# Statistics of two tiles in one interleaved read, in an attention and mixture-of-experts kernel

## The chip, the cores and the metric

One Trainium2 chip, all eight cores, each with a program of its own half sequence. The time is device microseconds of the slowest core; the median of several runs counts. Engines: TensorE (PE; its weight loads are PEld), VectorE (DVE), ScalarE (ACT), GpSimd (POOL), SyncE (SP).

## The reference

Shapes: x is (4, 1024, 128) in float32; 16 experts of width 64, 8 of them chosen per token, and a shared one.

```python
x = L0_attn_x
x = x + attn(_layernorm(x, axis=-1), W1, b1_, W2, b2_)
x = x + ffn(_layernorm(x, axis=-1), gate_w, w_gate, w_up, w_down, sw_gate, sw_up, sw_down)

def _layernorm(x, axis=-1, eps=1e-05):
    m = jnp.mean(x, axis=axis, keepdims=True)
    v = jnp.var(x, axis=axis, keepdims=True)
    return (x - m) / jnp.sqrt(v + eps)

def attn(x, W1, b1_, W2, b2_):
    h = jnp.tanh(jnp.einsum('btd,ed->bte', x, W1) + b1_)
    s = jnp.einsum('bte,oe->bto', h, W2) + b2_
    e = jnp.exp(s - jnp.max(s, axis=1, keepdims=True))
    return jnp.cumsum(e * x, axis=1) / jnp.cumsum(e, axis=1)

def ffn(x, ...):
    # cosine logits against gate_w, sigmoid, the best 8 of 16, normalized to sum 1;
    # silu(x w_gate) * (x w_up) w_down of the chosen experts, weighted, plus the shared one
    ...
```

## The kernel before

A core takes the 1,024 tokens of one sequence in eight tiles of 128 tokens (tokens on partitions, 128 features along the row), in four pieces of two tiles; its own 512 tokens are the last four tiles. Each engine's program is written out by hand in one order, and engines wait for each other by semaphores, so an instruction that waits holds all that stand behind it on its engine.

**First normalization** (all eight tiles). The pieces of x are loaded by four transfers, two issued by SyncE and two by ScalarE. VectorE computes for each tile a statistics operation (`spread_of`, L385) over the 128 features. It leaves six numbers per token: count, mean and sum of squared deviations of the even elements, and the same of the odd ones. An aggregation (`joined`, L391) makes mean and variance of the tile from them (mv1). `plus_eps` (L396) adds eps to both variances of a piece. GpSimd raises them to the power -0.5 (rstd, L328). For pieces 0 and 1 VectorE computes shift = -mean * rstd (L401) and ScalarE normalizes (xn, L223); pieces 2 and 3 are normalized by VectorE itself (`scaled`, L438). VectorE's order in this stage: statistics 0, 1, aggregations of piece 0, statistics 2, var_eps 0, statistics 3, aggregations 1, var_eps 1, shift 0, statistics 4, 5, shift 1, aggregations 2, statistics 6, var_eps 2, statistics 7, aggregations 3, var_eps 3, then `scaled` and `turned` (L444), the copies of the transposed pieces.

TensorE first runs 14 keep-warm matmuls (L656, on a constant tile; nobody reads them), then transposes xn piece by piece (`turn_xn`, L667), multiplies by W1 (`hidden`, L672) and forms the scores (L678). Then come maximum, exponential, prefix sums by a scan along the transposed tokens (num_t, L500), and transposes back.

**Second normalization** (the four own tiles). VectorE's `attend` (L509) makes att = numerator / denominator + x for each tile; its order is att 0, att 1, statistics 0, 1, att 2, aggregations of pair 0, att 3, var_eps 0, statistics 2, 3, aggregations of pair 1, var_eps 1. GpSimd makes the two rstd (L351) and VectorE xf = (att - mean) * rstd for a pair (`normalize2`, L526), the reciprocal of the variances between them. TensorE meanwhile runs 7 keep-warm matmuls (WARM_ATT), adds att to the result's banks (L740), runs one more keep-warm matmul (WARM_NORM), and then `turn_xf` for both pairs (L747). ScalarE copies and rounds the transposed pairs (xft_hi, L273), VectorE takes the remainder (xft_lo, L547). TensorE's next work in its order is the first expert products with xft_hi (L762, L763), then logits (L755, L756) and low parts (L766). From there the route (top 8), the gate and up products, the shares (L579) and the down products (L831, L832, L835) follow; GpSimd makes low halves of operands.

The norm of xf, which the cosine logits need, comes from the variance: norm2 (L564) = 4 * D * variance * inv_var.

Of the kernel before, what the change touches and what calls it, by code (L numbers as in the profile page):

```python
# [21 lines left out]
GU_PARTS = 4  # L22
PART_W = PAIRS * CHUNK_W // GU_PARTS
EPS = 1e-5
NORM_EPS = 1e-12


# [8 lines left out]
def attention_moe_kernel(nc: bass.Bass, x, small, gate_w, pair_select, gate_up, down_w, out):  # L36
# [3 lines left out]
    ALU = mybir.AluOpType  # L40
# [4 lines left out]
    with ctx:  # L45
        def sb(name, shape, dt=f32):
            return ctx.enter_context(nc.sbuf_tensor(name, shape, dt))

        def word(ap):
# [38 lines left out]


        xin = sb("xin", [P, 2 * TILES, D])  # L90
        bn1 = sb("bn1", [P, 2 * TILES, 6])
        mv1 = sb("mv1", [P, 2 * TILES, 2])
        var_eps1 = sb("var_eps1", [P, 2 * TILES])
        rstd1 = sb("rstd1", [P, 2 * TILES])
        shift1 = sb("shift1", [P, 2 * TILES])
        xn = sb("xn", [P, 2 * TILES, D])
# [12 lines left out]
        att = sb("att", [P, TILES, D])  # L109


        bn2 = sb("bn2", [P, TILES, 6])
        mv2 = sb("mv2", [P, TILES, 2])
        var_eps2 = sb("var_eps2", [P, TILES])
        rstd2 = sb("rstd2", [P, TILES])
        inv_var = sb("inv_var", [P, TILES])
        norm2 = sb("norm2", [P, TILES])
        norm2_floor = sb("norm2_floor", [P, TILES])
        half_inv = sb("half_inv", [P, TILES])
        xf = sb("xf", [P, TILES, D])  # L120
# [42 lines left out]

        names = """w1_in columns_in gate_w_in select_in gu_in_a gu_in_b dn_in
            minus_half_set ones_set zeros_set warm_set pool_ones_set ident_set upto_set negated
            stats1_dve stats1_joint stats1_set rstd1_set shift1_set xn_act xn_dve xnt_ps xnt_act xnt_dve hid_ps hid_set
            score_ps low_set top_ps neg_top_dve neg_top_set weight_set prefix_set sums_dve sums_set xw_set prefix_ps xwt_ps
            den_ps inv_den_set num_set num_ps att_set
            stats2_dve stats2_joint stats2_set rstd2_set norm2_dve norm2_set half_inv_set xf_set xft_ps xft_hi_set xft_lo_set
            gw_dve gw_n2_set gw_inv_set gw_diag_set gwt_ps gwt_dve gwt_set select_set  # L170
            gu_hi_set gu_lo_set dn_hi_set dn_lo_set select_zero comb_zero
            logit_ps half_dve half_logit_set tanh_set route_dve comb_set comb_ps comb_t_set
# [2 lines left out]
        s = {n: ctx.enter_context(nc.semaphore(n)) for n in names}  # L175
        x_loaded = [ctx.enter_context(nc.semaphore(f"x_loaded{k}")) for k in range(PIECES)]
# [200 lines left out]
        def _(dve):  # L377
# [2 lines left out]
            nc.vector.memset(ones[:], 1.0).then_inc(s["ones_set"], 1)  # L380
            nc.vector.memset(zeros[:], 0.0).then_inc(s["zeros_set"], 1)

            def spread_of(src, bn, t, done):

                nc.vector.bn_stats(bn[:, t, :], src[:, t, :]).then_inc(s[done], 1)  # L385

            def joined(bn, mv, ts, done, joint):

                for t in ts:
                    dve.wait_ge(s[done], t + 1)  # L390
                    last = nc.vector.bn_aggr(mv[:, t, :], bn[:, t, :])  # L391
                last.then_inc(s[joint], 1)

            def plus_eps(mv, var_eps, ts, k, joint, ready):
                dve.wait_ge(s[joint], k + 1)
                nc.vector.tensor_scalar(var_eps[:, ts.start:ts.stop], mv[:, ts.start:ts.stop, 1], EPS, None,  # L396
                                        ALU.add).then_inc(s[ready], 1)

            def shift(k):
                dve.wait_ge(s["rstd1_set"], k + 1)  # L400
                nc.vector.scalar_tensor_tensor(out=shift1[:, tiles_of(k)], in0=mv1[:, tiles_of(k), 0], scalar=-1.0,  # L401
                                               in1=rstd1[:, tiles_of(k)], op0=ALU.mult,
                                               op1=ALU.mult).then_inc(s["shift1_set"], 1)

            def joined1(k):
                joined(bn1, mv1, piece_tiles(k), "stats1_dve", "stats1_joint")

            def plus_eps1(k):
                plus_eps(mv1, var_eps1, piece_tiles(k), k, "stats1_joint", "stats1_set")


            dve.wait_ge(x_loaded[0], 16)
            spread_of(xin, bn1, 0, "stats1_dve")
            spread_of(xin, bn1, 1, "stats1_dve")
            joined1(0)
            dve.wait_ge(x_loaded[1], 16)
            spread_of(xin, bn1, 2, "stats1_dve")
            plus_eps1(0)
            spread_of(xin, bn1, 3, "stats1_dve")
            joined1(1)  # L420
            plus_eps1(1)
            shift(0)
            dve.wait_ge(x_loaded[2], 16)
            spread_of(xin, bn1, 4, "stats1_dve")
            spread_of(xin, bn1, 5, "stats1_dve")
            shift(1)
            joined1(2)
            dve.wait_ge(x_loaded[3], 16)
            spread_of(xin, bn1, 6, "stats1_dve")
            plus_eps1(2)  # L430
            spread_of(xin, bn1, 7, "stats1_dve")
            joined1(3)
            plus_eps1(3)

            def scaled(k):
                dve.wait_ge(s["rstd1_set"], k + 1)
                for t in piece_tiles(k):
                    last = nc.vector.tensor_scalar(xn[:, t, :], xin[:, t, :], mv1[:, t, 0:1], rstd1[:, t:t + 1],  # L438
                                                   ALU.subtract, ALU.mult)
# [68 lines left out]
            def attend(t):  # L508
                nc.vector.scalar_tensor_tensor(  # L509
                    out=att[:, t, :], in0=ps_num[t // PIECE_TILES][:, tile(t % PIECE_TILES)], scalar=inv_den[:, t:t + 1],  # L510
                    in1=xin[:, TILES + t, :], op0=ALU.mult, op1=ALU.add).then_inc(s["att_set"], 1)

            def spread2(t):
                dve.wait_ge(s["att_set"], t + 1)
                spread_of(att, bn2, t, "stats2_dve")

            def joined2(p):
                joined(bn2, mv2, piece_tiles(p), "stats2_dve", "stats2_joint")

            def plus_eps2(p):  # L520
                plus_eps(mv2, var_eps2, piece_tiles(p), p, "stats2_joint", "stats2_set")

            def normalize2(p):
                dve.wait_ge(s["rstd2_set"], p + 1)
                for t in piece_tiles(p):
                    last = nc.vector.tensor_scalar(xf[:, t, :], att[:, t, :], mv2[:, t, 0:1], rstd2[:, t:t + 1],  # L526
                                                   ALU.subtract, ALU.mult)
                last.then_inc(s["xf_set"], 1)

            dve.wait_ge(s["num_ps"], 1)  # L530
            attend(0)
            attend(1)
            spread2(0)
            spread2(1)
            dve.wait_ge(s["num_ps"], 2)
            attend(2)
            joined2(0)
            attend(3)
            plus_eps2(0)
            spread2(2)  # L540
            spread2(3)
            joined2(1)
            plus_eps2(1)
            def input_low(p):

                dve.wait_ge(s["xft_hi_set"], p + 1)
                nc.vector.tensor_tensor(xft_lo[:, piece(p)], ps_xft[p][:, 0:PW], word(xft_hi[:, piece(p)]),  # L547
                                        ALU.subtract).then_inc(s["xft_lo_set"], 1)

            normalize2(0)  # L550
            dve.wait_ge(s["stats2_set"], 2)
            nc.vector.reciprocal(inv_var[:], var_eps2[:]).then_inc(s["norm2_dve"], 1)
# [8 lines left out]
            input_low(0)  # L561

            dve.wait_ge(s["norm2_dve"], 1)
            nc.vector.scalar_tensor_tensor(out=norm2[:], in0=mv2[:, :, 1], scalar=4.0 * D, in1=inv_var[:],  # L564
                                           op0=ALU.mult, op1=ALU.mult).then_inc(s["norm2_dve"], 1)
            dve.wait_ge(s["norm2_dve"], 2)
            nc.vector.tensor_scalar(norm2_floor[:], norm2[:], 4 * NORM_EPS ** 2, None,
                                    ALU.max).then_inc(s["norm2_set"], 1)
# [28 lines left out]
            for t in range(TILES):  # L597
                last = nc.vector.max(best[:, t, :], tanh_half[:, t, :])
# [4 lines left out]
            for t in range(TILES):  # L603
                last = nc.vector.match_replace(struck[:, t, :], best[:, t, :], tanh_half[:, t, :], -2.0)
# [330 lines left out]
```

## Time and profile before

| | |
|---|---|
| Time, median of 3 runs | 48.41 us (48.39 to 48.61) |
| The profiled execution | 48.61 us; span of its slowest core, core 4, 46.6 us |
| Spans of cores 0 to 7 | 46.1, 46.1, 46.3, 46.5, 46.6, 46.3, 46.0, 45.7 us |
| TensorE, matmuls | 41.2 us busy, 89% |
| VectorE | 30.8 us busy, 66%, 119 instructions |
| GpSimd | 27.3 us busy, 59% |
| ScalarE | 23.1 us busy, 50% |
| Granted TensorE clock, core 4 | 1.000 |

The span runs from a core's first to its last instruction; the time holds some 2 us more around it. A share of the span says how much an engine works, not whether the end waits for it: that is read from the chain of work that ended last, and stage by stage.

### The profile page before, as it was taken

The page shows a single profiled execution, that of the slowest core. Times are in us where ns is not written, and L with a number is a line of the kernel's source. Part 1 is how long each engine was busy: PE and PEld are TensorE (multiplying, and loading weights), DVE is VectorE, ACT ScalarE, POOL GpSimd, SP SyncE. Part 2 cuts the span into 40 slices and gives each one's busy share as a digit, 9 for nine tenths or more (in the row PEclk, how much of TensorE's full clock was granted, in tenths as well). Part 3 has the DMA queues.
Part 4 walks back from the last instruction along what each step waited for, and adds up shares of the span by engine and source line. Part 5 has one row for each costly group of instructions (what it writes and reads, how often), then busy time and mean ns, then how long its engine had stood idle before and what let it go on. Part 6 is the DMA issues. An engine that isn't in the chain of part 4 may idle for free.

```text
span 46.5 us, 755 instructions; the slowest of 8 cores (45.7 to 46.6 us)
## 1 busy us (share of the span) xinstructions
PE 41.2 (89%) x232; PEld 30.6 (66%) x232; DVE 30.8 (66%) x119; ACT 23.1 (50%) x46; POOL 27.3 (59%) x36
## 2 busy tenths in 40 slices
PE   0999997799998899996999999999999999999500
PEld 0333233479954767584999778867898889899300
DVE  2206778759347899999627999899951965476300
ACT  0075098644607999503308759358803939233200
POOL 4950748201920799290670059999999999990000
PEclk9999999999999999999999999999999999999999
DMA  0297799996100000000000000000000000000060
GB/s 0 61 258 115 176 303 287 271 343 225 56 0 0 0 0 0 7 0 0 14 0 0 0 0 0 0 0 0 0 0 0 0 0 0 14 0 0 1 218 7
DMA packets 1667, 2.74 MB, mean 59 GB/s; under 512 B 336, under 2 KB 1248, under 8 KB 1664
## 3 DMA queue, kind: packets, MB, share of 16 engines
q1 hardware_dynamic: 1056, 2.29, 18.5%
q10 hardware_dynamic: 608, 0.40, 2.8%
q8 instruction: 2, 0.03, 0.2%
q14 instruction: 1, 0.01, 0.0%
HBM read 2.44 MB, written 0.26 MB: 58 GB/s over the span
## 4 chain that ended last, share of the span: by engine, by line
PE 77%; DVE 13%; issue 2%; ACT 1%
PE bank L656 14%; PE bank L766 9%; PE bank L762 9%; PE bank L763 9%; PE bank L672 5%; PE bank L835 4%; PE bank L809 4%; PE bank L831 4%; PE bank L832 4%; PE bank L678 4%; DVE xf L526 3%; PE bank L708 2%; DVE att L509 2%; PE bank L667 2%; DVE bn L385 2%
## 5 line engine op out<-in xcount | busy, mean ns | idle before, releaser
L656 PE MATMUL bank<-warm 128*128 128x512 bf16 x32 | 10.9, 478 | 1.1 <-DVE warm L379 1.1
L373 POOL TENSOR_TENSOR h_lo<-hfull,h_hi 128x512 fp32r<-128x512 f32 x7 | 8.8, 1293 | 0.1
L339 POOL TENSOR_TENSOR gu_lo<-gu,gu_hi 128x256 fp32r<-128x256 f32 (+1 forms) x9 | 6.1, 701 | 2.3 <-DVE xw L475 2.3
L762 PE MATMUL bank<-xft_hi,gu_hi 128*128 128x512 f32 (+1 forms) x20 | 7.4, 374 | 0.0
L656 PEld LDWEIGHTS bank<-warm 128*128 128x128 bf16 x32 | 3.7, 121 | 5.4 <-issue 3.4
L763 PE MATMUL bank<-xft_hi,gu_lo 128*128 128x512 f32 (+1 forms) x20 | 7.1, 361 | 0.0
L766 PE MATMUL bank<-xft_lo,gu_hi 128*128 128x512 f32 (+1 forms) x20 | 7.0, 366 | 0.0
L277 ACT ACTIVATE silu<-bank 128x512 f32<-128x512 f32 x8 | 4.7, 594 | 3.1 <-PE bank L766 3.0
L579 DVE TENSOR_TENSOR hfull<-prod,bank 128x512 f32<-128x512 f32 x7 | 4.7, 684 | 2.2 <-PE bank L809 2.2
L281 ACT CAST h_hi<-hfull 128x512 fp32r<-128x512 f32 x7 | 4.2, 617 | 2.0 <-DVE hfull L579 1.9
L574 DVE TENSOR_TENSOR prod<-silu,bank 128x512 f32<-128x512 f32 x7 | 4.8, 684 | 0.1
L361 POOL TENSOR_TENSOR dn_lo<-dn,dn_hi 128x640 fp32r<-128x640 f32 (+1 forms) x2 | 2.8, 1436 | 3.1 <-DVE comb_hl L619 3.1
L328 POOL TENSOR_TENSOR rstd<-var_eps,minus_half 128x2 f32<-128x2 f32 x4 | 2.7, 702 | 2.8 <-DVE var_eps L396 2.8
L831 PE MATMUL bank<-h_hi,dn_hi 128*128 128x256 f32 x16 | 4.2, 282 | 0.0
L832 PE MATMUL bank<-h_hi,dn_lo 128*128 128x256 f32 x16 | 4.2, 281 | 0.0
L763 PEld LDWEIGHTS bank<-xft_hi,gu_lo 128*128 128x128 f32 x20 | 3.8, 188 | 0.5
L766 PEld LDWEIGHTS bank<-xft_lo,gu_hi 128*128 128x128 f32 x20 | 3.6, 189 | 0.6
L762 PEld LDWEIGHTS bank<-xft_hi,gu_hi 128*128 128x128 f32 x20 | 3.8, 188 | 0.3
L385 DVE BATCH_NORM_STATS2 bn<-xin 128x6 f32<-128x128 f32 x8 | 2.0, 279 | 2.6 <-DMA xin<-x 2.6
L835 PE MATMUL bank<-h_lo,dn_hi 128*128 128x256 f32 x16 | 3.6, 287 | 0.0
L672 PE MATMUL bank<-xnt,w1t 128*128 128x256 f32 x8 | 2.6, 409 | 0.6 <-ACT xnt L228 0.3
L831 PEld LDWEIGHTS bank<-h_hi,dn_hi 128*128 128x128 f32 x16 | 3.0, 188 | 0.1
(123 smaller groups left out, 80.7 us busy)
## 6 DMA issues: line engine op xcount, KB each, us to landing
gu<-gate_up SPq DMA_DIRECT2D x1, 576.0 KB, 8.4
dn<-down_w SPq DMA_DIRECT2D x1, 576.0 KB, 9.8
gu<-gate_up SPq DMA_DIRECT2D x1, 512.0 KB, 7.5
xin<-x ACTq DMA_DIRECT2D x2, 128.0 KB, 4.1
xin<-x SPq DMA_DIRECT2D x2, 128.0 KB, 3.9
select_f<-pair_select SPq DMA_DIRECT2D x1, 128.0 KB, 9.6
out_t<-result_t ACTq DMA_DIRECT2D x1, 128.0 KB, 2.0
out_t<-result_t SPq DMA_DIRECT2D x1, 128.0 KB, 2.0
```

Source lines behind the costliest of these rows:

```text
L277: nc.scalar.activation(silu[c][:], ps_gate[c % 2][:], ACT.Silu).then_inc(s["silu_set"], 1)
L339: nc.gpsimd.tensor_tensor(gu_lo[:, cols], gu[:, cols], word(gu_hi[:, cols]), ALU.subtract).then_inc(s["gu_lo_set"], 1)
L373: nc.gpsimd.tensor_tensor(h_lo[c][:], hfull[c][:], word(h_hi[c][:]), ALU.subtract).then_inc(s["h_lo_pool"], 1)
L574: nc.vector.tensor_tensor(prod[c][:], silu[c][:], ps_up[c % 2][:], ALU.mult).then_inc(s["prod_set"], 1)
L656: mm(bank[free][:], warm[:], warm[:].unsqueeze(1).broadcast_to([P, TILES, P]), start=True, stop=True)
L672: mm(ps_hid[k][:, 0:PW], w1t[:], xnt[:, piece(k)], start=True, stop=True).then_inc(s["hid_ps"], 1)
L762: mm(out_[:, tokens], gu_hi[:, cols], xft_hi[:, tokens], start=True, stop=False)
L763: mm(out_[:, tokens], gu_lo[:, cols], xft_hi[:, tokens], start=False, stop=False)
L766: return mm(out_[:, tokens], gu_hi[:, first:first + P], xft_lo[:, tokens], start=False, stop=True)
L831: mm(ps_y[p][:, 0:PW], dn_hi[:, cols], h_hi[c][:, piece(p)], start=False, stop=False)
L832: mm(ps_y[p][:, 0:PW], dn_lo[:, cols], h_hi[c][:, piece(p)], start=False, stop=False)
L835: return mm(ps_y[p][:, 0:PW], dn_hi[:, c * D:(c + 1) * D], h_lo[c][:, piece(p)], start=False, stop=c == LAST)
```

## The change

One statistics operation now reads the two tiles of a piece alternately: feature 0 of the first tile, feature 0 of the second, feature 1 of the first, and so on, 256 elements in all. Its even elements are then the first tile and its odd ones the second, so that the six numbers are count, mean and sum of squared deviations of either tile. The aggregations and mv1, mv2 are gone. `plus_eps` multiplies the sum of squares by 1/D and adds eps in one instruction. Mean and sum are read from bn1 and bn2 in their places. In the first stage VectorE's order becomes spread1(0), plus_eps1(0), spread1(1), plus_eps1(1), shift 0, spread1(2), shift 1, plus_eps1(2), spread1(3), plus_eps1(3); in the second the pair's statistics wait for both att tiles, and plus_eps2(0) stands ahead of att 3.

```diff
-            def spread_of(src, bn, t, done):
-
-                nc.vector.bn_stats(bn[:, t, :], src[:, t, :]).then_inc(s[done], 1)
-
-            def joined(bn, mv, ts, done, joint):
-
-                for t in ts:
-                    dve.wait_ge(s[done], t + 1)
-                    last = nc.vector.bn_aggr(mv[:, t, :], bn[:, t, :])
-                last.then_inc(s[joint], 1)
-
-            def plus_eps(mv, var_eps, ts, k, joint, ready):
-                dve.wait_ge(s[joint], k + 1)
-                nc.vector.tensor_scalar(var_eps[:, ts.start:ts.stop], mv[:, ts.start:ts.stop, 1], EPS, None,
+            def spread_of(src, bn, k, done):
+
+                nc.vector.bn_stats(bn[:, tiles_of(k), :].rearrange("p t s -> p (t s)"),
+                                   src[:, tiles_of(k), :].rearrange("p t d -> p d t")).then_inc(s[done], 1)
+
+            def plus_eps(bn, var_eps, k, done, ready):
+                dve.wait_ge(s[done], k + 1)
+                nc.vector.tensor_scalar(var_eps[:, tiles_of(k)], bn[:, tiles_of(k), SQUARES], 1.0 / D, EPS, ALU.mult,
                                         ALU.add).then_inc(s[ready], 1)
...
+            def spread1(k):
+                dve.wait_ge(x_loaded[k], 16)
+                spread_of(xin, bn1, k, "spread1_set")
...
-            dve.wait_ge(x_loaded[0], 16)
-            spread_of(xin, bn1, 0, "stats1_dve")
-            spread_of(xin, bn1, 1, "stats1_dve")
-            joined1(0)
-            dve.wait_ge(x_loaded[1], 16)
-            spread_of(xin, bn1, 2, "stats1_dve")
+            spread1(0)
             plus_eps1(0)
-            spread_of(xin, bn1, 3, "stats1_dve")
-            joined1(1)
+            spread1(1)
             plus_eps1(1)
             shift(0)
-            dve.wait_ge(x_loaded[2], 16)
-            spread_of(xin, bn1, 4, "stats1_dve")
-            spread_of(xin, bn1, 5, "stats1_dve")
+            spread1(2)
             shift(1)
-            joined1(2)
-            dve.wait_ge(x_loaded[3], 16)
-            spread_of(xin, bn1, 6, "stats1_dve")
             plus_eps1(2)
-            spread_of(xin, bn1, 7, "stats1_dve")
-            joined1(3)
+            spread1(3)
             plus_eps1(3)
...
+            def spread2(p):
+                dve.wait_ge(s["att_set"], PIECE_TILES * (p + 1))
+                spread_of(att, bn2, p, "spread2_set")
...
             attend(0)
             attend(1)
             spread2(0)
-            spread2(1)
             dve.wait_ge(s["num_ps"], 2)
             attend(2)
-            joined2(0)
+            plus_eps2(0)
             attend(3)
-            plus_eps2(0)
-            spread2(2)
-            spread2(3)
-            joined2(1)
+            spread2(1)
             plus_eps2(1)
...
-            nc.vector.scalar_tensor_tensor(out=norm2[:], in0=mv2[:, :, 1], scalar=4.0 * D, in1=inv_var[:],
+            nc.vector.scalar_tensor_tensor(out=norm2[:], in0=bn2[:, :, SQUARES], scalar=4.0, in1=inv_var[:],
                                            op0=ALU.mult, op1=ALU.mult).then_inc(s["norm2_dve"], 1)
```

## Rows read from the trace of the kernel before

**Rows 1.** Spans and granted clock of the cores: core 4 and die 0

```profile
core 4: 46.6 us, clock 1.000
...
die 0 (median of its cores): 46.2 us, clock 1.000
```

**Rows 2.** Chain that ended last, core 4: start us, us, what

```profile
21.66 0.44 PE bank L747 x2
...
43.55 0.13 PE bank L835
```

**Rows 3.** Busy us (instructions) of each engine in one stretch, core 4

```profile
core 4: us, PE busy (x) PEld busy (x) DVE busy (x) ACT busy (x) POOL busy (x), PEclk, DMA share, GB/s
21.66:28.00 6.34, 6.34 (x43) 5.75 (x44) 4.59 (x29) 2.85 (x8) 2.41 (x3) 1.00 0.01 3
```

**Rows 4.** VectorE groups by shape, core 4: statistics of att, aggregations

```profile
L391 DVE BATCH_NORM_AGGREGATE mv<-bn 128x2 f32<-128x6 f32 x12 | 1.7, 169 | 0.0
...
L385 DVE BATCH_NORM_STATS2 bn<-att 128x6 f32<-128x128 f32 x4 | 0.9, 278 | 0.0
```

**Rows 5.** VectorE groups by shape, core 4: nearest rows for the price

```profile
L475 DVE TENSOR_TENSOR xw<-xn,weight 128x256 f32<-128x256 f32 x2 | 0.8, 422 | 0.3 <-ACT weight L256 0.3
...
L500 DVE TENSOR_TENSOR_SCAN num_t<-zeros,prefix,bank 128x256 f32<-128x256 f32 x1 | 0.7, 748 | 0.0
...
L468 DVE TENSOR_REDUCE neg_top<-bank 128x1 f32<-128x128 f32 x1 | 0.3, 293 | 0.6 <-PE bank L702 0.6
...
L590 DVE TENSOR_REDUCE cosine<-bank 128x64 f32<-128x128 f32 x1 | 0.3, 291 | 1.1 <-PE bank L756 1.1
...
L453 DVE TENSOR_TENSOR gw_sq<-gw 16x128 f32<-16x128 f32 x1 | 0.3, 270 | 0.0
```

**Rows 6.** Instructions in time, VectorE, core 4: start us, us, what [idle before]

```profile
17.66 0.61 DVE L509 SCALAR_TENSOR_TENSOR att<-bank,inv_den,xin 128x128 f32<-128x128 f32 x2
...
18.98 0.32 DVE L509 SCALAR_TENSOR_TENSOR att<-bank,inv_den,xin 128x128 f32<-128x128 f32 x1
...
19.22 0.16 DVE L396 TENSOR_SCALAR var_eps<-mv 128x2 f32<-128x2 f32 x1
...
19.29 0.48 DVE L385 BATCH_NORM_STATS2 bn<-att 128x6 f32<-128x128 f32 x2
...
20.02 0.17 DVE L396 TENSOR_SCALAR var_eps<-mv 128x2 f32<-128x2 f32 x1
...
20.19 0.60 DVE L526 TENSOR_SCALAR xf<-att,mv,rstd 128x128 f32<-128x128 f32 x2
...
21.00 0.60 DVE L526 TENSOR_SCALAR xf<-att,mv,rstd 128x128 f32<-128x128 f32 x2
```

**Rows 7.** Instructions in time, GpSimd, core 4: the first rstd

```profile
19.45 0.70 POOL L351 TENSOR_TENSOR rstd<-var_eps,minus_half 128x2 f32<-128x2 f32 x1 [0.84 <-DVE var_eps L396]
```

**Rows 8.** Instructions in time, TensorE and ScalarE, core 4, 20.6 to 21.9 us

```profile
20.64 0.38 PE L656 MATMUL bank<-warm 128*128 128x512 bf16 x1
...
20.85 0.32 PE L747 MATMUL bank<-ident,xf 128*128 128x128 f32 x1
...
21.32 0.37 ACT L273 CAST xft_hi<-bank 128x256 fp32r<-128x256 f32 x1 [2.06 <-PE bank L747]
...
21.83 0.19 PEld L762 LDWEIGHTS bank<-xft_hi,gu_hi 128*128 128x128 f32 x1
```

**Rows 9.** Instructions in time, VectorE and TensorE, core 4, first stage

```profile
6.41 0.49 DVE L385 BATCH_NORM_STATS2 bn<-xin 128x6 f32<-128x128 f32 x2 [1.14 <-DMA xin<-x]
...
6.81 0.14 DVE L401 SCALAR_TENSOR_TENSOR shift<-mv,rstd 128x2 f32<-128x2 f32 x1
...
6.82 0.27 PE L667 MATMUL bank<-ident,xn 128*128 128x128 f32 x1
```

**Rows 10.** Instructions in time, VectorE and TensorE, core 2, first stage

```profile
3.66 0.49 DVE L385 BATCH_NORM_STATS2 bn<-xin 128x6 f32<-128x128 f32 x2 [2.17 <-DMA xin<-x]
...
4.46 0.15 DVE L396 TENSOR_SCALAR var_eps<-mv 128x2 f32<-128x2 f32 x1
...
6.73 0.30 PE L667 MATMUL bank<-ident,xn 128*128 128x128 f32 x1 [1.05 <-ACT xn L223]
```

More of the change, by code:

```diff
@@ L24 @@
 EPS = 1e-5
+MEAN, SQUARES = 1, 2
 NORM_EPS = 1e-12
@@ L90, in attention_moe_kernel @@
         xin = sb("xin", [P, 2 * TILES, D])
-        bn1 = sb("bn1", [P, 2 * TILES, 6])
-        mv1 = sb("mv1", [P, 2 * TILES, 2])
+        bn1 = sb("bn1", [P, 2 * TILES, 3])
         var_eps1 = sb("var_eps1", [P, 2 * TILES])
@@ L109, in attention_moe_kernel @@
         att = sb("att", [P, TILES, D])
-        bn2 = sb("bn2", [P, TILES, 6])
-        mv2 = sb("mv2", [P, TILES, 2])
+        bn2 = sb("bn2", [P, TILES, 3])
         var_eps2 = sb("var_eps2", [P, TILES])
@@ L165, in attention_moe_kernel @@
             minus_half_set ones_set zeros_set warm_set pool_ones_set ident_set upto_set negated
-            stats1_dve stats1_joint stats1_set rstd1_set shift1_set xn_act xn_dve xnt_ps xnt_act xnt_dve hid_ps hid_set
+            spread1_set stats1_set rstd1_set shift1_set xn_act xn_dve xnt_ps xnt_act xnt_dve hid_ps hid_set
             score_ps low_set top_ps neg_top_dve neg_top_set weight_set prefix_set sums_dve sums_set xw_set prefix_ps xwt_ps
             den_ps inv_den_set num_set num_ps att_set
-            stats2_dve stats2_joint stats2_set rstd2_set norm2_dve norm2_set half_inv_set xf_set xft_ps xft_hi_set xft_lo_set
+            spread2_set stats2_set rstd2_set norm2_dve norm2_set half_inv_set xf_set xft_ps xft_hi_set xft_lo_set
             gw_dve gw_n2_set gw_inv_set gw_diag_set gwt_ps gwt_dve gwt_set select_set
@@ L400, in shift @@
                 dve.wait_ge(s["rstd1_set"], k + 1)
-                nc.vector.scalar_tensor_tensor(out=shift1[:, tiles_of(k)], in0=mv1[:, tiles_of(k), 0], scalar=-1.0,
+                nc.vector.scalar_tensor_tensor(out=shift1[:, tiles_of(k)], in0=bn1[:, tiles_of(k), MEAN], scalar=-1.0,
                                                in1=rstd1[:, tiles_of(k)], op0=ALU.mult,
                                                op1=ALU.mult).then_inc(s["shift1_set"], 1)
-            def joined1(k):
-                joined(bn1, mv1, piece_tiles(k), "stats1_dve", "stats1_joint")
+            def spread1(k):
+                dve.wait_ge(x_loaded[k], 16)
+                spread_of(xin, bn1, k, "spread1_set")
             def plus_eps1(k):
-                plus_eps(mv1, var_eps1, piece_tiles(k), k, "stats1_joint", "stats1_set")
-            dve.wait_ge(x_loaded[0], 16)
-            spread_of(xin, bn1, 0, "stats1_dve")
-            spread_of(xin, bn1, 1, "stats1_dve")
-            joined1(0)
-            dve.wait_ge(x_loaded[1], 16)
-            spread_of(xin, bn1, 2, "stats1_dve")
+                plus_eps(bn1, var_eps1, k, "spread1_set", "stats1_set")
+            spread1(0)
             plus_eps1(0)
-            spread_of(xin, bn1, 3, "stats1_dve")
-            joined1(1)
+            spread1(1)
             plus_eps1(1)
             shift(0)
-            dve.wait_ge(x_loaded[2], 16)
-            spread_of(xin, bn1, 4, "stats1_dve")
-            spread_of(xin, bn1, 5, "stats1_dve")
+            spread1(2)
             shift(1)
-            joined1(2)
-            dve.wait_ge(x_loaded[3], 16)
-            spread_of(xin, bn1, 6, "stats1_dve")
             plus_eps1(2)
-            spread_of(xin, bn1, 7, "stats1_dve")
-            joined1(3)
+            spread1(3)
             plus_eps1(3)
@@ L437, in scaled @@
                 for t in piece_tiles(k):
-                    last = nc.vector.tensor_scalar(xn[:, t, :], xin[:, t, :], mv1[:, t, 0:1], rstd1[:, t:t + 1],
+                    last = nc.vector.tensor_scalar(xn[:, t, :], xin[:, t, :], bn1[:, t, MEAN:MEAN + 1], rstd1[:, t:t + 1],
                                                    ALU.subtract, ALU.mult)
@@ L511, in attend @@
                     in1=xin[:, TILES + t, :], op0=ALU.mult, op1=ALU.add).then_inc(s["att_set"], 1)
[L513 to L518, printed above, removed]
+            def spread2(p):
+                dve.wait_ge(s["att_set"], PIECE_TILES * (p + 1))
+                spread_of(att, bn2, p, "spread2_set")
             def plus_eps2(p):
-                plus_eps(mv2, var_eps2, piece_tiles(p), p, "stats2_joint", "stats2_set")
+                plus_eps(bn2, var_eps2, p, "spread2_set", "stats2_set")
             def normalize2(p):
@@ L525, in normalize2 @@
                 for t in piece_tiles(p):
-                    last = nc.vector.tensor_scalar(xf[:, t, :], att[:, t, :], mv2[:, t, 0:1], rstd2[:, t:t + 1],
+                    last = nc.vector.tensor_scalar(xf[:, t, :], att[:, t, :], bn2[:, t, MEAN:MEAN + 1], rstd2[:, t:t + 1],
                                                    ALU.subtract, ALU.mult)
```

## The prediction

> **What bounds the kernel now.** First the spans of the cores: core 4, the slowest, is the one profiled, with 46.6 us; the median core of the other die has 46.2 [rows 1]. The granted clock is 1.000 there, so no part of the sum is a clock effect. Then the chain of work that ended last on core 4. From the second transpose pair of the feed-forward input at 21.66 us to the last matmul at 43.55 us it names TensorE only [rows 2]. The table of stretches agrees: between 21.66 and 28.00 us TensorE is busy 6.34 of 6.34 us [rows 3]. So what the change is worth is read at two places: how much earlier TensorE can begin that unbroken stretch, and how much earlier the attention stage can begin. All that follows the stretch's start (route, shares, down products) takes its cue from TensorE and moves along with it.
>
> **What the change takes away.** Twelve 128-column statistics of 278 ns and twelve aggregations of 169 ns [rows 4] become six statistics of 256 columns. The six var_eps operations stay, now with a multiplication and an addition in one instruction, which I cost at nothing extra, as their 2-element operands are all fixed cost. The waits change too: a pair's statistics now wait for both tiles.
>
> **The price of the new statistics** isn't in the trace, as none of its statistics reads 256 columns, nor two tiles in turn. Length first: an elementwise operation takes 270 ns with 128 columns and 422 ns with 256 [rows 5], some 0.15 us more, so 278 + 150 = 0.42 us. The order of the read second: it hops 512 bytes forth and back at every element. The nearest row is the reduction behind cosine, which also alternates between two places and takes 291 ns for 128 elements, against 293 ns for the straight one [rows 5]; but that reads PSUM, not SBUF. The lower end is 0.28 us (as for 128 columns). For the upper end I take the slowest 256-column operation of the engine, the scan with 748 ns [rows 5], so 0.75 us. I take 0.42 us, as the hopping reduction shows no surcharge.
>
> The Trainium skill speaks against this value (Vector Engine (DVE) Microarchitecture Reference, § 5.2 Measured stream behaviour on trn2, "The SBUF access granule: adjacent pairs"): a port keeps its full rate only if consecutive elements come in runs of two adjacent words, and hopping at every element costs about 0.65 cycle per element. That would be an estimated 0.17 us more for 256 columns, 0.59 us in all. The same passage has a one-source operation that alternates between two regions at full rate, and the row of the PSUM reduction shows none of the surcharge; no row here reads SBUF in this way.
>
> **The second normalization, step by step** (core 4, times of before in brackets). Consecutive operations of VectorE overlap: two statistics of 0.278 take 0.48 us, so the next starts 0.08 early; two att operations of 0.335 take 0.61, so 0.06 early. A dependent one starts 0.03 to 0.04 us after the end of the other [rows 6, 7].
> - att 0 and 1 end at 18.27 as before. The paired statistics start at 18.31 and end at 18.73.
> - att 2 starts at 18.31 + 0.34 = 18.65.
> - var_eps for the first pair starts behind it, at 18.90, and ends at 19.06 (19.38): two aggregations are gone ahead of it, and it now stands before att 3.
> - GpSimd starts the first rstd 0.07 us later, at 19.13 (19.45), and ends after 0.70 at 19.83 (20.15) [rows 7].
> - att 3 starts at 18.97 (18.98) and ends at 19.30. The att matmuls on TensorE see no change.
> - The second paired statistics run from 19.33 to 19.75, var_eps from 19.78 to 19.95 (20.02 to 20.19).
> - The second rstd starts at 20.02 and ends at 20.72. Before it was 20.19 + 0.07 = 20.26 to 20.96, and the xf behind it began 0.04 later.
> - xf 0 and 1 start at 19.88 (20.19, which was 0.04 behind the first rstd) and end at 20.49 (20.80).
> - xf 2 and 3 start at 20.76 (21.00) and end at 21.36 (21.60).
>
> So VectorE is 0.31 us ahead for the first pair and 0.24 us for the second. TensorE can use only a part of it. It is busy with the att products and a keep-warm matmul that starts at 20.64 and holds it for 0.21 us, so the first transposes of xf began at 20.85 [rows 8], not only because xf was ready at 20.80. They can't move; only the weight load can come ahead of them, which makes the pair about 0.06 us shorter. ScalarE's copy of them started at 21.32 and took 0.37 [rows 8]; it now ends at 21.63 instead of 21.69. The second pair of transposes moves to 21.40 (21.66), but the first products behind them need that copy. They begin at 21.63 + 0.04 = 21.67 instead of 21.83 (it stood 0.17 behind 21.66, after the two weight loads of the transposes) [rows 8]. **Gain: 0.16 us**, not 0.24. The other 0.08 us are hidden behind the copy. What VectorE gains behind that is cover only, since TensorE's stretch has no gap [rows 3].
>
> **The first normalization.** On core 4 the third piece lands at 6.41. The shift for piece 1 stands behind its statistics: it starts at 6.41 + 0.34 = 6.75 instead of 6.81 [rows 9]. ScalarE's xn, the transposes and the copy behind them follow. Gain 0.06 us. The earlier rstd of the first piece buys nothing there, since TensorE begins the first transposes at 6.82, right behind its warm-ups [rows 9].
> On core 2 it is otherwise. The first transposes ended an idle time of 1.05 us for xn [rows 10], and xn depends on the first var_eps, which started 0.80 us after the first statistics (3.66 to 4.46) and would now start after 0.42 + 0.04 = 0.46. Gain up to 0.34 us on such a core. The end is set by the slowest core, so the smaller gain counts, unless the slowest core of a typical run is of the second kind.
>
> **Sum.** Profiled execution: 48.61 us, which is core 4's span of 46.6 and 2.0 around it; less 0.16 and 0.06 gives 48.39. The median of the runs shown is 48.41, 0.2 under the profiled one, so in a typical run no core waits for its third piece as long as core 4 did here. The first term lies between 0 (warm-ups bind) and 0.34; I keep 0.06. Forecast: 48.41 - 0.22 = **48.19 us**.
>
> **Rivals.**
> 1. The typical slowest core is like core 2: the first term is 0.1 to 0.34. Time 47.9 to 48.15. For it: the median core of die 0 spans 0.4 us less than core 4, and the median run is 0.2 under the profiled one. Against it: the warm-ups give a floor [rows 9], and one core of eight is enough to hold the time.
> 2. The hopping read costs something, but less than the scan's rate. Each 0.1 us of surcharge counts twice in the second normalization, since both statistics lie in one chain (statistics, att 2, att 3, statistics). The 0.24 us in front of the second transposes are used up at 0.12 us a piece. Taking the middle between 0.42 and 0.75, that is 0.59, gives 2 x 0.17 - 0.24 = +0.10, so 48.5 us. For it: the read alternates at every element. Against it: the reduction from PSUM. The Trainium skill's passage named above gives the same 0.59 as an estimate.
> 3. Slower than before: the statistics read at the scan's rate, 0.75 us. Then 2 x 0.33 - 0.24 = +0.42 us in the second stage, and nothing lost in the first on a core that is bound by its warm-ups: 48.8 us, on a core like core 4 0.27 more, 49.1. It decides from 0.66 us per statistics on, where the loss passes 0.24 us. Only the unlike scan speaks for it.
>
> **How the numbers follow.** Half a per cent, about what a measurement of this kernel can tell from no change, is 0.24 us. Chances: forecast (gain 0.1 to 0.24) 0.40, rival 1 0.33, rival 2 0.14, rival 3 0.09, anything else 0.04. The likeliest case is thus within 0.5%, right below its edge. Faster by over 0.5%: rival 1 and some of the forecast's edge, 0.38. Within: 0.48. Slower: 0.14 (rival 3, the worst part of rival 2, half of the rest). The range goes from 47.95, which holds nearly all of rival 1, to 48.60, which holds rival 2. The forecast's own range is 48.15 to 48.31.
>
> **What would show it.** Statistics of 128x256 six times at 0.42 us; no aggregations. The second rstd about 0.24 us earlier against att 0. The first transposes of xf still right behind a keep-warm matmul, and the first products behind ScalarE's copy. From there to the end the same length as before, 21.83 to 43.68 us. On cores like core 2 the first transposes 0.3 us earlier. Statistics of over 0.54 us would make the forecast wrong in sign; a first-stage gain that all eight cores share would make it too small.

## The result, and the profile after

The changed kernel takes 48.19 us in the median of 20 runs (47.79 to 48.58), the kernel before 48.48 us in 20 runs of its own (48.04 to 48.67). The ratio is 0.9951 with a 95% interval of 0.993 to 0.9972: by it a gain of 0.24 us, between 0.14 and 0.34 (the two medians lie 0.29 apart). Against the prediction's half a per cent the point lies on the edge; that it is faster at all is clear of noise. A few executions of the kernels in this document were slow, as the profiled one of the changed kernel's repetition with 101.33 us, whose distances therefore aren't read: medians count them, ratios leave them out. The three runs shown ahead of the prediction had a median of 48.41, so against those the forecast of 48.19 asked for less than against the 20.

The page's head and its row of engines, for the slowest core:

```profile
span 45.9 us, 737 instructions; the slowest of 8 cores (45.3 to 45.9 us)
...
PE 41.0 (89%) x232; PEld 30.8 (67%) x232; DVE 29.6 (64%) x101; ACT 23.2 (51%) x46; POOL 27.4 (60%) x36
```

VectorE is down from 119 to 101 instructions (twelve aggregations and half of the twelve statistics are gone) and from 30.8 to 29.6 us. The profiled execution took 47.79 us, the shortest of the 20, against 48.61 for the profiled one of before, which was among the longest. So the two spans (46.6 in [rows 1], and here) can't be subtracted:

```profile
core 3: 45.9 us, clock 1.000
...
die 0 (median of its cores): 45.6 us, clock 1.000
```

What can be compared are distances inside a core, from start to start, and I use three: from the first statistics to ScalarE's copy of the first transposed piece, which differs between cores; from the first att to the weights of the first expert product, which repeats within 0.02 us on all cores of an execution; and from there to VectorE's copy of the result, which repeats within 0.07. Between the first and the second lies a stretch of 10.29 us from the copy to the first att, the same in both kernels on most cores.

The price of the new statistics, VectorE groups by shape (against [rows 4] and [rows 5]):

```profile
L384 DVE BATCH_NORM_STATS2 bn<-xin 128x6 f32<-128x256 f32 x4 | 1.7, 426 | 2.3 <-DMA xin<-x 2.3
...
L384 DVE BATCH_NORM_STATS2 bn<-att 128x6 f32<-128x256 f32 x2 | 0.9, 434 | 0.1
```

0.43 us, as estimated from length alone (0.42). The second normalization on core 3, VectorE (start us, us, what), against [rows 6]:

```profile
17.35 0.61 DVE L490 SCALAR_TENSOR_TENSOR att<-bank,inv_den,xin 128x128 f32<-128x128 f32 x2
...
17.99 0.43 DVE L384 BATCH_NORM_STATS2 bn<-att 128x6 f32<-128x256 f32 x1
...
18.60 0.16 DVE L389 TENSOR_SCALAR var_eps<-bn 128x2 f32<-128x2 f32 x1
...
19.04 0.43 DVE L384 BATCH_NORM_STATS2 bn<-att 128x6 f32<-128x256 f32 x1
...
19.51 0.17 DVE L389 TENSOR_SCALAR var_eps<-bn 128x2 f32<-128x2 f32 x1
...
19.59 0.60 DVE L504 TENSOR_SCALAR xf<-att,bn,rstd 128x128 f32<-128x128 f32 x2
...
20.52 0.61 DVE L504 TENSOR_SCALAR xf<-att,bn,rstd 128x128 f32<-128x128 f32 x2
```

and GpSimd's second rstd, against [rows 7]:

```profile
19.76 0.73 POOL L350 TENSOR_TENSOR rstd<-var_eps,minus_half 128x2 f32<-128x2 f32 x1 [0.23 <-DVE var_eps L389]
```

The first att stands at 17.35 here and at 17.66 in [rows 6]. Measured from the first att, var_eps of the first pair starts at 1.25 (before 1.56), xf 0 at 2.24 (2.53), xf 2 at 3.17 (3.34). So VectorE is 0.3 us ahead for the first pair and 0.17 for the second. TensorE and ScalarE, against [rows 8]:

```profile
20.33 0.38 PE L630 MATMUL bank<-warm 128*128 128x512 bf16 x1
...
20.54 0.27 PE L721 MATMUL bank<-ident,xf 128*128 128x128 f32 x1
...
20.96 0.37 ACT L272 CAST xft_hi<-bank 128x256 fp32r<-128x256 f32 x1 [2.01 <-PE bank L721]
...
21.18 0.14 PEld L721 LDWEIGHTS bank<-ident,xf 128*128 128x128 f32 x1 [0.50 <-DVE xf L504]
...
21.45 0.19 PEld L736 LDWEIGHTS bank<-xft_hi,gu_hi 128*128 128x128 f32 x1
```

The first transposes of xf still start right behind the keep-warm matmul, 3.19 us behind the first att, as before. ScalarE's copy is at 3.61 instead of 3.66, the second transposes are at 3.83 instead of 4.00. The weights of the first expert product are loaded at 4.10 instead of 4.17. Of VectorE's 0.17 us some 0.07 reach TensorE. Behind it the stretch has no gap, as in [rows 3]:

```profile
core 3: us, PE busy (x) PEld busy (x) DVE busy (x) ACT busy (x) POOL busy (x), PEclk, DMA share, GB/s
21.45:27.60 6.15, 6.15 (x42) 5.57 (x41) 4.46 (x28) 2.79 (x7) 2.39 (x3) 1.00 0.01 3
```

The chain that ended last on core 3 begins, unlike that of core 4 in [rows 2], with the keep-warm matmuls:

```profile
1.13 5.67 PE bank L630 x14
...
21.18 0.44 PE bank L721 x2
...
43.27 0.42 DVE result_t L621
```

In the execution of before, core 4, that copy stands at

```profile
43.71 0.42 DVE result_t L647
```

From the first expert product (21.45) to the copy of the result (43.27) this execution takes 21.77 to 21.83 us, 21.79 in the mean of the cores, and the one of before 21.82 to 21.88, 21.86 in the mean. So 0.07 us more are gained behind the first expert product, as much as ahead of it. A part of it, 0.02 to 0.03 us, is there by the reduction behind cosine (2.24 us behind the first product before, 2.22 now); what shortens the rest isn't shown.

In the first normalization the cores fall into two kinds. Core 5, VectorE and TensorE, against core 2 of before [rows 10]:

```profile
3.77 0.43 DVE L384 BATCH_NORM_STATS2 bn<-xin 128x6 f32<-128x256 f32 x1 [2.28 <-DMA xin<-x]
...
4.24 0.17 DVE L389 TENSOR_SCALAR var_eps<-bn 128x2 f32<-128x2 f32 x1
...
6.52 0.41 PE L641 MATMUL bank<-ident,xn 128*128 128x128 f32 x2 [0.52 <-ACT xn L222]
```

var_eps starts 0.47 us after the statistics instead of 0.80, TensorE has been idle for 0.52 us, and the copy of the first transposed piece stands 3.19 us behind the first statistics. In the execution of before seven of eight cores had 3.51 there. Core 3 is of the other kind:

```profile
3.82 0.43 DVE L384 BATCH_NORM_STATS2 bn<-xin 128x6 f32<-128x256 f32 x1 [2.33 <-DMA xin<-x]
...
6.64 0.27 PE L641 MATMUL bank<-ident,xn 128*128 128x128 f32 x1
...
7.06 0.37 ACT L227 COPY xnt<-bank 128x256 f32<-128x256 f32 x1 [0.25 <-PE bank L641]
```

3.24 us, without idle time of TensorE ahead of the transposes: its 14 keep-warm matmuls end only at 6.80. By core it is 3.19 to 3.59 us here, 3.29 in the mean; in the execution of before the mean is 3.59.

### The profile page after: what moved, and what is told of

The parts are those of the page before. It is cut to its first block, busy times and chain, and to the rows that moved or that the text cites. A ratio compares the mean times of both kernels' runs of the same rounds, so it can differ in the third digit from the quotient of the medians.

```text
span 45.9 us, 737 instructions; the slowest of 8 cores (45.3 to 45.9 us)
## 1 busy us (share of the span) xinstructions
PE 41.0 (89%) x232; PEld 30.8 (67%) x232; DVE 29.6 (64%) x101; ACT 23.2 (51%) x46; POOL 27.4 (60%) x36
## 4 chain that ended last, share of the span: by engine, by line
PE 77%; DVE 11%; issue 2%; POOL 2%; ACT 1%
PE bank L630 13%; PE bank L736 9%; PE bank L740 9%; PE bank L737 9%; PE bank L646 5%; PE bank L809 5%; PE bank L783 4%; PE bank L805 4%; PE bank L806 4%; PE bank L652 4%; PE bank L682 3%; DVE att L490 2%; DVE bn L384 2%; POOL rstd L350 2%; PE bank L641 2%
## 5 line engine op out<-in xcount | busy, mean ns | idle before, releaser
L384 DVE BATCH_NORM_STATS2 bn<-xin 128x6 f32<-128x256 f32 x4 | 1.7, 426 | 2.3 <-DMA xin<-x 2.3
L806 PEld LDWEIGHTS bank<-h_hi,dn_lo 128*128 128x128 f32 x16 | 3.0, 188 | 0.1
```

Source lines behind the costliest of these rows:

```text
L806: mm(ps_y[p][:, 0:PW], dn_lo[:, cols], h_hi[c][:, piece(p)], start=False, stop=False)
```

## The experiments

Nine further kernels, and three runs that repeat one. Each ratio is to runs of the kernel before on the same chip. They ran on three chips, and the changed kernel itself ran beside its variants on the third only; its 20 runs of the result stand apart. The diffs are cut to their core.

### The first stage alone, and the second alone

```diff
 # against the changed kernel: the second stage as before
             spread2(0)
+            spread2(1)
             dve.wait_ge(s["num_ps"], 2)
             attend(2)
+            joined2(0)
+            attend(3)
             plus_eps2(0)
-            attend(3)
-            spread2(1)
+            spread2(2)
+            spread2(3)
+            joined2(1)
             plus_eps2(1)
```

> The paired statistics in the first normalization alone; the second is as before. Theory A (most of the gain comes from the first stage, as the slowest core of a typical run waits for its first piece): 0.15 to 0.25 us faster than before, and on each core the first copy of a transposed piece stands up to 0.31 us closer to the first statistics. Theory B (my sum: 0.06 here, the rest in the second stage): 0.03 to 0.08 us faster. In both, the second normalization keeps its 4.17 us from the first att to the first expert product.

Measured: 48.48 us against 48.63, ratio 0.9978 (0.9955 to 1.0002). From the first att to the first expert product all eight cores keep 4.16 to 4.17 us. The copy of the first transposed piece stands 3.19 to 3.20 us behind the first statistics on six cores, 3.35 and 3.63 on the two others. The time falls between the two theories (0.11 us, interval 0 to 0.22) and excludes neither. The distances speak for the first: the profile's slowest core, core 4, has 3.20, and its chain begins with the landing of x.

```diff
 # against the kernel before: the second stage as changed
             spread2(0)
-            spread2(1)
             dve.wait_ge(s["num_ps"], 2)
             attend(2)
-            joined2(0)
+            plus_eps2(0)
             attend(3)
-            plus_eps2(0)
-            spread2(2)
-            spread2(3)
-            joined2(1)
+            spread2(1)
             plus_eps2(1)
```

> The paired statistics in the second normalization alone. Theory A: the first expert product stands 4.10 us behind the first att (before 4.17), on all eight cores, so 0.07 us faster. Theory B (my sum): 4.01 us and 0.16 us faster.

Measured: 48.50 us against 48.63, ratio 0.9974 (0.9941 to 1.0008). Core 2: the first att on VectorE, ScalarE's copy, the weights of the first expert product:

```profile
17.09 0.61 DVE L509 SCALAR_TENSOR_TENSOR att<-bank,inv_den,xin 128x128 f32<-128x128 f32 x2
...
20.70 0.37 ACT L273 CAST xft_hi<-bank 128x256 fp32r<-128x256 f32 x1 [2.00 <-PE bank L743]
...
21.19 0.19 PEld L758 LDWEIGHTS bank<-xft_hi,gu_hi 128*128 128x128 f32 x1
```

21.19 - 17.09 = 4.10 us, and 4.09 or 4.10 on all other cores. That is the distance of the changed kernel, and not the 4.01 that my sum asked for. The two halves, 0.22% and 0.26%, add up to about the 0.49% of the whole, but neither interval alone excludes zero, and the whole was measured apart, so the sum proves little. The second half's 0.13 us has an interval from -0.04 to 0.29, which holds both theories: only the distance decides. From the first expert product to the copy of the result this kernel has 21.82 to 21.84 us, the one with the first stage alone 21.83 to 21.86, the three other kernels with the second stage of before 21.82 to 21.90 (means 21.85 and 21.86), and all kernels with both stages changed 21.76 to 21.83 (means 21.79 and 21.80). So the 0.07 us behind the product come in full only with both halves. What shortens this stretch is open.

### The read without hops

```diff
-                                   src[:, tiles_of(k), :].rearrange("p t d -> p d t")).then_inc(s[done], 1)
+                                   src[:, tiles_of(k), :].rearrange("p t d -> p (t d)")).then_inc(s[done], 1)
```

> The changed kernel with both tiles of a piece read one after the other instead of alternately (256 consecutive elements; the even and odd results are then mixed over both tiles, so the statistics aren't those of the tiles). If the hop between tiles costs nothing: statistics of 0.43 us as in the changed kernel, and its time within 0.1 us. If a hop costs 0.65 cycle per element, as a page of the Trainium skill has it: 0.17 us less per statistics than with the hop, 0.26 us, and up to 0.1 us faster.

Measured: 48.53 us against 48.63, ratio 0.9984 (0.9959 to 1.0009). The changed kernel had 0.9951 (0.993 to 0.9972) in the result's runs: the point lies 0.16 us above it, more than the 0.1 expected, and the intervals only just overlap, so the time doesn't settle the question. The statistics do:

```profile
L384 DVE BATCH_NORM_STATS2 bn<-xin 128x6 f32<-128x256 f32 x4 | 1.7, 422 | 2.9 <-DMA xin<-x 2.9
...
L384 DVE BATCH_NORM_STATS2 bn<-att 128x6 f32<-128x256 f32 x2 | 0.9, 428 | 0.1
```

422 and 428 ns against 426 and 434: the hop of 512 bytes at every element costs 4 to 6 ns in 256 elements. From the first att to the first expert product it has the 4.10 us of the changed kernel. Rivals 2 and 3 have no ground.

### The keep-warm matmul ahead of the transposes of xf

```diff
-WARM_START, WARM_TOP, WARM_WEIGHT, WARM_DEN, WARM_NUM, WARM_ATT, WARM_NORM = 14, 2, 4, 2, 1, 7, 1
+WARM_START, WARM_TOP, WARM_WEIGHT, WARM_DEN, WARM_NUM, WARM_ATT, WARM_NORM = 14, 2, 4, 2, 1, 7, 0
```

> The changed kernel without the one keep-warm matmul ahead of the transposes of xf. Theory A (that matmul, not VectorE, sets the first transposes): they begin 2.98 us behind the first att instead of 3.19, ScalarE's copy 0.21 us earlier, and then the second pair of transposes at 3.83 binds, so that the first expert product stands at 4.00 instead of 4.10: 0.1 us faster than the changed kernel. Rival: VectorE's xf sets them and they stay at 3.19, or TensorE becomes slower behind the gap: no gain.

Measured: 48.29 us against 48.63, ratio 0.9939 (0.9914 to 0.9965). Core 2: first att, first transposes of xf, ScalarE's copy, weight loads of the second transposes, weights of the first product:

```profile
17.40 0.61 DVE L490 SCALAR_TENSOR_TENSOR att<-bank,inv_den,xin 128x128 f32<-128x128 f32 x2
...
20.37 0.38 PE L721 MATMUL bank<-ident,xf 128*128 128x128 f32 x2
...
20.79 0.37 ACT L272 CAST xft_hi<-bank 128x256 fp32r<-128x256 f32 x1 [1.79 <-PE bank L721]
...
21.22 0.20 PEld L721 LDWEIGHTS bank<-ident,xf 128*128 128x128 f32 x2 [0.70 <-DVE xf L504]
...
21.38 0.19 PEld L736 LDWEIGHTS bank<-xft_hi,gu_hi 128*128 128x128 f32 x1
```

Transposes at 2.97 us, copy at 3.39, second transposes at 3.82, product at 3.98 (3.98 to 4.00 on all cores; 4.10 with the matmul). As expected, to 0.02 us. Of the time this can't be said as firmly: the changed kernel didn't run beside it, and its 0.9951 in the result's runs lies 0.06 us above this kernel, well inside the intervals.

Here the copy has ended at 20.79 + 0.37 = 21.16, 0.22 us ahead of the product's weights, and those are loaded 0.16 us behind the start of the second transposes, right behind their two weight loads. In the kernel before it was the same, core 4:

```profile
21.66 0.20 PEld L747 LDWEIGHTS bank<-ident,xf 128*128 128x128 f32 x2 [0.61 <-DVE xf L526]
```

and the product's weights 0.17 behind, at 21.83 [rows 8].

The same edit on the kernel before:

> The kernel before without the one keep-warm matmul ahead of the transposes of xf. If VectorE's xf and that matmul were level there: the transposes stay at 3.18 us behind the first att (0.04 behind the end of xf), ScalarE's copy at 3.65, the first expert product at 4.15 to 4.17: nothing gained, so that the matmul costs something only with the paired statistics. Rival: transposes at 2.98 as in the changed kernel, then the statistics had never set them.

Measured: one run of 48.87 us, too few for a time; its distances count. Core 2: first att, xf 0 and 1, first transposes, weights of the first product:

```profile
18.06 0.61 DVE L509 SCALAR_TENSOR_TENSOR att<-bank,inv_den,xin 128x128 f32<-128x128 f32 x2
...
20.59 0.60 DVE L526 TENSOR_SCALAR xf<-att,mv,rstd 128x128 f32<-128x128 f32 x2
...
21.24 0.44 PE L747 MATMUL bank<-ident,xf 128*128 128x128 f32 x2
...
22.22 0.19 PEld L762 LDWEIGHTS bank<-xft_hi,gu_hi 128*128 128x128 f32 x1
```

3.18 us to the transposes and 4.16 to the product, as with the matmul. There xf ends 0.05 us ahead of the transposes (20.59 + 0.60 = 21.19), so the matmul filled a wait. With the paired statistics the same matmul costs 0.1 us at the first expert product: it has become the bound.

### Late statistics

```diff
+            dve.wait_ge(s["att_set"], TILES)
+            nc.vector.memset(filler[:], 0.0)
             spread2(1)
             plus_eps2(1)
```

> The changed kernel with a fill of 128x128 (0.17 us, next start after some 0.10 to 0.14) in front of the second paired statistics, which makes xf 2 and 3 that much later. If the copy of the first pair sets the first expert products: the second transposes move from 3.83 to about 3.95 us behind the first att and the product stays at 4.10 to 4.12. If the second transposes set it: the product moves by the whole 0.12 us, to 4.22.

Measured: 48.24 us, one run. Core 2: first att, copy, second transposes, weights of the first product:

```profile
17.45 0.61 DVE L491 SCALAR_TENSOR_TENSOR att<-bank,inv_den,xin 128x128 f32<-128x128 f32 x2
...
21.07 0.37 ACT L273 CAST xft_hi<-bank 128x256 fp32r<-128x256 f32 x1 [2.01 <-PE bank L724]
...
21.36 0.44 PE L724 MATMUL bank<-ident,xf 128*128 128x128 f32 x2 [0.33 <-DVE xf L505]
...
21.55 0.19 PEld L739 LDWEIGHTS bank<-xft_hi,gu_hi 128*128 128x128 f32 x1
```

The fill delays xf 2 by 0.08 us, somewhat less than expected. The second transposes come at 3.91 instead of 3.83, and the product stays at 4.10, on all eight cores. So in the changed kernel the second pair of xf isn't what the first product waits for. It waits for ScalarE's copy of the first pair: the copy ends at 21.07 + 0.37 = 21.44, and the weights are loaded 0.11 us later.

The weights of the first expert product thus have two bounds, and the later one counts. Means over the eight cores, in us:

| Kernel | From the copy's end to the weights | From the second transposes to the weights | Bound |
|---|---|---|---|
| before | 0.13 | 0.17 | second transposes |
| changed | 0.11 | 0.27 | copy |
| changed, late statistics | 0.11 | 0.20 | copy |
| changed, no keep-warm matmul ahead of xf | 0.22 | 0.17 | second transposes |

The smallest value of each column is the hand-over itself: 0.11 us from the copy, 0.17 us for the second transposes. In the kernel before the two bounds were only 0.02 us apart.

### Fewer keep-warm matmuls at the start

```diff
-WARM_START, WARM_TOP, WARM_WEIGHT, WARM_DEN, WARM_NUM, WARM_ATT, WARM_NORM = 14, 2, 4, 2, 1, 7, 1
+WARM_START, WARM_TOP, WARM_WEIGHT, WARM_DEN, WARM_NUM, WARM_ATT, WARM_NORM = 12, 2, 4, 2, 1, 7, 1
```

> The changed kernel with 12 keep-warm matmuls at the start instead of 14. Theory A (on many cores the warm-ups, not the statistics, now set the first transposes): the copy of the first transposed piece stands 3.20 us behind the first statistics on nearly all cores, where it stood up to 3.95 us behind them on the cores bound by warm-ups; 0.05 to 0.2 us faster than the changed kernel. Rival: TensorE's pace steps up later without them, or the slowest core is bound by the landing of its first piece anyway: no gain, or a loss.

Measured: 48.15 us against 48.66, ratio 0.9885 (0.9836 to 0.9934), where the changed kernel had 0.9951 in the result's runs. To see why, first a core with 14 of them, core 5 of the kernel without the matmul ahead of xf. Statistics, transposes, copy:

```profile
3.35 0.43 DVE L384 BATCH_NORM_STATS2 bn<-xin 128x6 f32<-128x256 f32 x1 [1.86 <-DMA xin<-x]
...
6.89 0.38 PE L641 MATMUL bank<-ident,xn 128*128 128x128 f32 x2
...
7.30 0.37 ACT L227 COPY xnt<-bank 128x256 f32<-128x256 f32 x1 [0.96 <-PE bank L641]
```

7.30 - 3.35 = 3.95 us, with no idle time of TensorE before the transposes: its first piece had landed early, and nothing came of it. Then core 5 with 12:

```profile
3.41 0.43 DVE L384 BATCH_NORM_STATS2 bn<-xin 128x6 f32<-128x256 f32 x1 [1.91 <-DMA xin<-x]
...
6.16 0.41 PE L641 MATMUL bank<-ident,xn 128*128 128x128 f32 x2 [0.95 <-ACT xn L222]
...
6.60 0.37 ACT L227 COPY xnt<-bank 128x256 f32<-128x256 f32 x1 [0.20 <-PE bank L641]
```

3.19 us, TensorE idle for 0.95. Over the five profiles with paired statistics in the first stage and 14 keep-warm matmuls, 24 of 40 cores have 3.18 to 3.21 us, the mean is 3.35 and the worst 3.95. Over the four with 12 it is 21 of 32, the mean is 3.26 and the worst 3.52. So the "nearly all cores" of the expectation didn't come; what went is the long end. The rival holds for a part of the cores: on 12 of the 32 the twelve matmuls run at 0.43 us each to their end at 6.43 to 6.44 us, and these hold all 11 that lie above 3.21. On some of them the transposes are slower too, 0.64 us for the pair instead of 0.41, as on core 4 of this kernel's repetition:

```profile
6.23 0.64 PE L641 MATMUL bank<-ident,xn 128*128 128x128 f32 x2
```

What holds the slowest core changes with it. With 14 matmuls its chain begins with them in four of the five profiles (with x in the fifth). With 12 it begins with the landing of x in two, and in the two others with the landing of `columns`, the small constants that ScalarE waits for ahead of the hidden layer, as on core 0 of this kernel:

```profile
1.70 7.45 DMA columns<-small
```

The next bound of the first stage is thus a landing, of x or of columns.

The same edit on the kernel before:

> The kernel before with 12 keep-warm matmuls at the start instead of 14. Theory A (there the statistics of the first piece set the first transposes on nearly all cores, 3.51 us behind the first statistics, and the warm-ups became a bound only with the paired statistics): within 0.1 us of the kernel before. Rival: the two matmuls cost something in either kernel: 0.2 us or more faster.

Measured: 48.39 us against 48.46, ratio 0.9994 (0.9955 to 1.0033): nothing that the runs can tell, so the rival's 0.2 us lie at the edge of the interval. All eight cores have 3.50 to 3.52 us. With 14 it was 18 of 24 in the three profiles with single statistics in the first stage, the worst being 4.13: there the 14 bound a quarter of the cores, with the paired statistics 16 of 40. So these two matmuls cost little before, and more once the statistics are faster.

### Together, and once more

> Both at once: 12 keep-warm matmuls at the start and none ahead of the transposes of xf. If the two stages add up as the trace of each says: 0.1 us for the second (first expert product 3.99 us behind the first att) and the gain of the shorter warm-up, so 0.15 to 0.3 us under the changed kernel, about 0.99 of the kernel before.

Measured: 48.24 us against 48.66, ratio 0.989 (0.9838 to 0.9942), 3.99 us from the first att to the product (3.98 to 4.00).

On the third chip the changed kernel and both shorter ones ran beside the kernel before with 48.46 us:

> The changed kernel once more, as the measure for its neighbours on one chip: 0.993 to 0.998 of the kernel before.

Measured: 48.37 us, ratio 0.9975 (0.9938 to 1.0012).

> The changed kernel with 12 keep-warm matmuls at the start, once more. Theory A: 0.1 to 0.3 us under the changed kernel beside it. Rival: the gap of the first time was chance: level with it.

Measured: 48.01 us, ratio 0.9922 (0.9887 to 0.9957). Against the changed kernel beside it that is 0.9922 / 0.9975 = 0.995, some 0.26 us, as expected; the two intervals overlap only from 0.9938 to 0.9957.

> 12 keep-warm matmuls at the start and none ahead of the transposes of xf, once more: 0.1 us under the one with 12 alone if the stages add up, and 0.2 to 0.4 us under the changed kernel beside it.

Measured: 48.04 us, ratio 0.9907 (0.9871 to 0.9943). Against the changed kernel beside it that is 0.9907 / 0.9975 = 0.993, so some 0.33 us; against the one with 12 alone 0.07 us by the ratios, while on the chip before the order was the other way (0.989 and 0.9885). So the runs can't tell the last 0.1 us from nothing, though the profile shows it at its place (3.99 to 4.00 us). Both kernels are faster than the kernel before, on two chips each.

## Why the prediction was right or wrong

The time was right, 48.19 us for 48.19, and its sign; that the figures agree to the last digit is luck. One term of the sum was too large, one too small, one was put at nothing and isn't, and the median of before was 0.07 us lower in the three runs than in the twenty.

- **Price of the statistics**: 0.42 us forecast, 0.43 measured. The elementwise operations of [rows 5] gave the length, the reduction from PSUM rightly said that the hop is free. The Trainium skill's rule of the granule (Vector Engine (DVE) Microarchitecture Reference, § 5.2 Measured stream behaviour on trn2) would have 0.17 us more; the run without hops shows 4 to 6 ns. The same passage's exception, a one-source operation that alternates between two regions at full rate, is what the trace agrees with.
- **VectorE in the second stage**: att 2, var_eps, att 3 and the second statistics came within 0.02 us of the forecast distances. xf 2 came at 3.17 us behind the first att, forecast 3.10: the two statistics took 0.01 us more each, var_eps began 0.04 behind them, and the second rstd took 0.73 us where I had 0.70.
- **First transposes of xf**: right, they didn't move, and the run without the keep-warm matmul shows why.
- **The step that failed, the first expert product**: the prediction put it at "21.63 + 0.04 = 21.67", 4.01 us behind the first att, a gain of 0.16 us; it came at 4.10, a gain of 0.07. The bound was named rightly: ScalarE's copy, whose end came at 3.98, forecast 3.97. What was mis-sized is the hand-over from the copy's end to the load of the weights, 0.04 us in the sum and 0.11 measured in every kernel that this copy binds. The 0.04 us were taken from waits of VectorE, and [rows 8] couldn't give the value: the 0.14 us there (21.69 to 21.83) are an upper limit only, as the second transposes bound the weights in the kernel before, as the prediction had it. They did so by 0.02 us; so of the copy's 0.05 us and those 0.02 the gain is made up.
- **Behind the first expert product**: the prediction expected the same length as before, as TensorE's stretch has no gap, and put this term at nothing. It is 0.07 us shorter (21.86 to 21.79). A stretch without a gap can still get shorter; what does it is open.
- **The first stage**: 0.06 us, too small. On a core that waits for its first piece the gain is 0.31 us, 3.51 to 3.20, as rival 1 had it (0.34 at most). On a core bound by its keep-warm matmuls it is less. In the mean of the cores, with 14 of them, it is 0.23 us (3.57 to 3.35). What a run gains depends on which kind its slowest core is: 0.11 us by the run with the first stage alone (0 to 0.22), some 0.10 by taking 0.07 ahead of the product and 0.07 behind it from the whole's 0.24. That is the lower end of rival 1, and the intervals exclude neither it nor the forecast.
- **Chances**: 0.48 for within half a per cent, 0.38 for faster. With 0.49% the result lies on the line between the two, so it speaks for neither.

## What to carry to other kernels

When a dependent stage gets faster, look for what fills its wait. Keep-warm matmuls tuned for the old length turn into the bound: with two of them gone at the start and one in the middle the kernel stands at 0.989 to 0.991 of the one before, the change alone at 0.995 to 0.998, so they hid half of the gain or more. Read a hand-over between two engines from rows in which the producer is the last thing that the consumer waits for; where another input comes last, the distance is only an upper limit. Here it was 0.11 us, not the 0.04 of another pair of engines and not the 0.14 of the row. And where the slowest of eight cores sets the time, compare distances inside a core as well: in the second stage they repeated to 0.02 us, while 20 runs each left an interval of 0.2% to either side.

## What was not expected of the hardware

- The statistics of 256 float32 elements read alternately from two places 512 bytes apart take 426 ns, straight 422 ns.
- The pace of the keep-warm matmuls of 512 columns changes in the first microseconds, and not at the same time on all cores. They start 0.43 us apart, which is the lower of the two clocks (1.2 GHz), and later 0.21 us apart, the upper (2.4 GHz), after TensorE has done nothing but these matmuls since 1.13 us. The granted clock reads 1.00 in that stretch all the same (core 3 of the changed kernel, 1.10 to 6.80 us). In one execution of the changed kernel 14 of them end at 6.00 us on core 5 (4.87 us long) and at 6.80 on core 3. Together with the landing of x this decides whether a core is bound by its warm-ups or by its first piece.
- The first statistics, which wait for the first piece of x, start between 3.2 and 4.5 us on different cores and executions, a spread of 1.3 us, some four times the 0.31 us that the change could bring in that stage.
